# Gated delta-rule attention with a mixture of experts: the second norm and the root norm taken by tokens, and the gate sums taken in the router's product

### Which function is being tuned?

```python
x = L0_attn_x                                   # (32, 256, 128) float32: 8192 tokens
xn = _layernorm(x, axis=-1)                     # first norm, no weights, eps 1e-5
x = x + attn(xn) + ffn(xn)

def attn(x):                                    # x is xn
    h = _layernorm(x, ln1_g, ln1_b)             # second norm: mean, variance, then * g + b
    h = _rmsnorm(h, rms_in_w)                   # root norm: h * rsqrt(mean(h * h) + 1e-6) * w
    q = _causal_conv_silu(h @ Wq, conv_q_w)     # k and v likewise; q and k then get an l2 norm
    g = -jnp.exp(A_log) * softplus(h @ Wa + dt_bias)     # 4 columns
    beta = sigmoid(h @ Wb)                               # 4 columns
    o = _gated_delta_rule(q, k, v, g, beta)
    o = _rmsnorm(o, o_norm_w) * silu(h @ Wg)
    x = x + o @ Wo
    h2 = _layernorm(x, ln2_g, ln2_b)
    return gelu(h2 @ W2 + b2) + x

def ffn(x):                                     # x is xn: 2 shared experts, 16 routed ones, top 4
    probs = softmax(x @ router_w.T)             # 16 columns
    ...
```

### What does the change do?

The gain and bias of the second norm are now applied while tokens still lie in rows. Once at the start TensorE makes rows of the gain and bias, the same in every partition, and the product of the bias with the gate weights (`norm_rows`). In each round VectorE multiplies the normalised tokens by their scale and the gain, tile by tile (`scaled_h`, slot 5), and adds the bias (`shifted_h`, slot 6). ScalarE sums the squares of each token (`mean_squares`, slot 6), GpSimd takes the reciprocal root (`roots`, slot 7) and ScalarE multiplies by it in place (`root_norm`, slot 7); `normalise` moves from slot 5 to slot 4. TensorE then turns the finished tokens (`features_h`) where the mean-square product stood. That product, its Ln and Exp, the squares of features and the multiplication `new_hn` are gone. The 8 gate columns are appended to the router's 16, weighted with the gain; the product is then scaled and shifted by small vectors from GpSimd. The feature tile `hn` gets two buffers.

```diff
-        dense.extend((name, g, hf) for name in ("xnT", "xsT") for hf in range(2))
+        dense.extend(("xnT", g, hf) for hf in range(2))
...
-        dense.extend(("rms", g, hf) for hf in range(2))
+        dense.extend(("hnT", g, hf) for hf in range(2))
+    dense.append(("rows", 0))
...
-        small, keys = [("router", r), ("ab", r)], [("qkv", r, 1, hf) for hf in range(2)]
+        small, keys = [("router", r)], [("qkv", r, 1, hf) for hf in range(2)]
...
-            dense += [("rms", r + 1, hf) for hf in range(2)]
+            dense += [("hnT", r + 1, hf) for hf in range(2)]
...
-        wrout = sb("wrout", [P, E])
+        wrout = sb("wrout", [P, E + 2 * H])
...
-                sp.wait_ge(*full_of(g, "rms", 1))
+                sp.wait_ge(*full_of(g, "hnT", 1))
...
+            def roots(g):
+                n = [0]
+                def link(ins):
+                    n[0] += 1
+                    ins.then_inc(pool_r.sem, 1)
+                    pool.wait_ge(pool_r.sem, pool_r.at(g, n[0]))
+                pool.wait_ge(hms_ready.sem, hms_ready.at(g, 1))
+                if not g:
+                    pool.wait_ge(rows_ready.sem, 1)
+                rsqrt_into(rho[:, :], hms[:, :], rtmp[:, :], K_EPS, link).then_inc(rho_ready.sem, 1)
+                pool.wait_ge(rho_ready.sem, rho_ready.at(g, 1))
+                pool.tensor_tensor(zscale[:], rs2[:], rho[:], ALU.mult)
+                link(pool.tensor_tensor(zshift[:], bc_mid(b_ab[:, :], TILES), bc_last(rho[:, :], 2 * H), ALU.mult))
+                pool.tensor_tensor(zshift[:], zshift[:], bc_mid(rowb[:, 0:2 * H], TILES), ALU.add) \
+                    .then_inc(zscale_ready.sem, 1)
+                assert n[0] == pool_r.per, n
...
+                    if after is not None and c == 7:
+                        roots(after)
...
-            def normalise_again(g):
-                act.wait_ge(xn_ready.sem, xn_ready.at(g, 1))
+            def mean_squares(g):
+                act.wait_ge(h_ready.sem, h_ready.at(g, 1))
                 for t in range(TILES):
-                    ins = act.activation(xs[:, t, :], xn_[g % 3][:, t, :], ACT.Copy, scale=rs2[:, t:t + 1])
-                ins.then_inc(xs_ready.sem, 1)
-            def features(g):
+                    ins = act.activation(hn_[g % 2][:, t * P:(t + 1) * P], hx[:, t, :], ACT.Square, scale=P ** -0.5,
+                                         accum_out=hms[:, t:t + 1])
+                ins.then_inc(hms_ready.sem, 1)
+            def root_norm(g):
+                act.wait_ge(rho_ready.sem, rho_ready.at(g, 1))
+                for t in range(TILES):
+                    ins = act.activation(hx[:, t, :], hx[:, t, :], ACT.Copy, scale=rho[:, t:t + 1])
+                ins.then_inc(hx_ready.sem, 1)
+            def features(g, name, dst):
                 for hf in range(2):
-                    act.wait_ge(*full_of(g, "xnT", hf))
-                    act.activation(half(xnT_[g % 2], hf), bank(g, "xnT", hf), ACT.Copy) \
-                        .then_inc(emptied(g, "xnT", hf), 1)
-                for hf in range(2):
-                    act.wait_ge(*full_of(g, "xsT", hf))
-                    act.activation(half(hT, hf), bank(g, "xsT", hf), ACT.Identity,
-                                   scale=vecs[:, V_LN1G:V_LN1G + 1], bias=vecs[:, V_LN1B:V_LN1B + 1]) \
-                        .then_inc(emptied(g, "xsT", hf), 1)
-            def feature_squares(g):
-                for hf in range(2):
-                    act.wait_ge(*copied(g, "xsT", hf))
-                for hf in range(2):
-                    act.activation(half(xin_flat, hf), half(hT, hf), ACT.Square).then_inc(hsq_ready.sem, 1)
-            def rms(g):
+                    act.wait_ge(*full_of(g, name, hf))
+                    act.activation(half(dst, hf), bank(g, name, hf), ACT.Copy).then_inc(emptied(g, name, hf), 1)
+            def small_exps(g, link):
                 act.preload_act_table_set("natural_log_exp_and_others")
-                if g:
-                    act.wait_ge(inv_ready.sem, inv_ready.at(g - 1, 1))
-                for hf in range(2):
-                    act.wait_ge(*full_of(g, "rms", hf))
-                    act.activation(half(rl[:, 0, :], hf), bank(g, "rms", hf), ACT.Ln, bias=k_(K_EPS)) \
-                        .then_inc(emptied(g, "rms", hf), 1)
-                act.wait_ge(*copied(g, "rms", 0))
-                act.wait_ge(*copied(g, "rms", 1))
-                act.activation(rl[:, 0, :], rl[:, 0, :], ACT.Exp, scale=-0.5).then_inc(rms_ready.sem, 1)
-            def small_exps(g, link):
-                act.preload_act_table_set("natural_log_exp_and_others")
-                act.wait_ge(*copied(g, "router"))
-                act.activation(er[:], lsh[:], ACT.Exp).then_inc(er_ready.sem, 1)
-                act.wait_ge(*copied(g, "ab"))
+                act.wait_ge(er_shifted.sem, er_shifted.at(g, 1))
+                act.activation(er[:], er[:], ACT.Exp).then_inc(er_ready.sem, 1)
+                act.wait_ge(zab_ready.sem, zab_ready.at(g, 1))
...
-                if c == 5 and after is not None:
+                if c == 4 and after is not None:
                     normalise(after)
                 if c == 6 and after is not None:
-                    normalise_again(after)
+                    mean_squares(after)
+                if c == 7 and after is not None:
+                    root_norm(after)
...
-                    features(after)
+                    features(after, "xnT", xnT_[after % 2])
                 gelu(r, 16)
-                if after is not None:
-                    feature_squares(after)
                 gelu(r, 17)
                 if g is not None:
                     merge(g)
                 if after is not None:
-                    rms(after)
+                    features(after, "hnT", hn_[after % 2])
...
-                    logits = bank(g, "router")[:, 0:TILES * E].rearrange("p (t e) -> p t e", e=E)
+                    both = bank(g, "router")[:, 0:TILES * (E + 2 * H)].rearrange("p (t n) -> p t n", n=E + 2 * H)
+                    logits = both[:, :, 0:E]
                     dve.wait_ge(*full_of(g, "router"))
                     link(dve.tensor_reduce(lmax[:], logits, AX.X, ALU.max))
-                    dve.tensor_tensor(lsh[:], logits, bc_last(lmax[:, :], E), ALU.subtract) \
+                    dve.tensor_tensor(er[:], logits, bc_last(lmax[:, :], E), ALU.subtract) \
+                        .then_inc(er_shifted.sem, 1)
+                    dve.wait_ge(zscale_ready.sem, zscale_ready.at(g, 1))
+                    dve.tensor_tensor(zab[:], both[:, :, E:], bc_last(zscale[:, :], 2 * H), ALU.mult) \
                         .then_inc(emptied(g, "router"), 1)
-                    dve.wait_ge(*full_of(g, "ab"))
-                    dve.tensor_tensor(zab[:], bank(g, "ab")[:, 0:TILES * 2 * H].rearrange("p (t n) -> p t n", n=2 * H),
-                                      bc_mid(rowb[:, 0:2 * H], TILES), ALU.add).then_inc(emptied(g, "ab"), 1)
+                    dve.wait_ge(*copied(g, "router"))
+                    dve.tensor_tensor(zab[:], zab[:], zshift[:], ALU.add).then_inc(zab_ready.sem, 1)
                 if c == 1:
                     decay_and_beta(g, link)
                 if c == 2:
                     dve.wait_ge(*full_of(g, "columns"))
                     two = bank(g, "columns")[:, 0:2 * NCH].rearrange("p (k c) -> p k c", k=2)
-                    dve.tensor_tensor(mcum, bc_last(two[:, 0], C), bc_mid(cst[:, C_UPTO:C_UPTO + C], NCH), ALU.mult) \
+                    if g:
+                        dve.wait_ge(*full_of(g - 1, "ogate", 1, 1))
+                    dve.tensor_tensor(mcum(g), bc_last(two[:, 0], C), bc_mid(cst[:, C_UPTO:C_UPTO + C], NCH), ALU.mult) \
...
+                if c == 6 and after is not None:
+                    shifted_h(after)
...
+                if c == 5 and after is not None:
+                    scaled_h(after)
...
-            def new_hn(g):
-                dve.wait_ge(rms_ready.sem, rms_ready.at(g, 1))
-                dve.wait_ge(*copied(g, "xsT", 1))
-                if g:
-                    dve.wait_ge(*full_of(g - 1, "ogate", 1, 1))
-                dve.tensor_tensor(hn[:], hT[:], rl[:, 0, :], ALU.mult).then_inc(hn_ready.sem, 1)
+            def scaled_h(g):
+                dve.wait_ge(xn_ready.sem, xn_ready.at(g, 1))
+                for t in range(TILES):
+                    ins = dve.scalar_tensor_tensor(out=hx[:, t, :], in0=xn_[g % 3][:, t, :], scalar=rs2[:, t:t + 1],
+                                                   in1=g_row, op0=ALU.mult, op1=ALU.mult)
+                ins.then_inc(h_scaled.sem, 1)
+            def shifted_h(g):
+                dve.wait_ge(h_scaled.sem, h_scaled.at(g, 1))
+                dve.tensor_tensor(hx, hx, bc_mid(b_row[:, :], TILES), ALU.add).then_inc(h_ready.sem, 1)
+            def norm_rows():
+                dve.wait_ge(*full_of(0, "rows"))
+                dve.tensor_copy(g_row, bank(0, "rows")[:, 0:P])
```

(122 more changed lines are left out.)

### Where does the old version spend its time?

The page is one execution under the profiler, slowest core; times in us unless marked ns, Lnnn a source line. Parts: engine busy times, 40 slices in busy tenths (PEclk is TensorE's granted clock), DMA queues, the critical chain, the costliest instruction groups (busy, mean ns, idle before and its releaser), DMA issues.

```text
span 1003.0 us, 43171 instructions
## 1 busy us (share of the span) xinstructions
PE 867.2 (86%) x19304; PEld 608.3 (61%) x19376; DVE 719.6 (72%) x1811; ACT 602.7 (60%) x1071; POOL 302.4 (30%) x380
## 2 busy tenths in 40 slices
PE   2685898899989999899989999999989999887964
PEld 1353575566666666666666665666666666655752
DVE  1557486778779777878779777878779776875352
ACT  5664576476946586476946587476946587243322
POOL 1040014242334223342334223342334223242141
PEclk9788999999999999999999999999999999978996
DMA  3134031331144021431144021431144021430100
GB/s 107 43 87 116 14 86 47 85 89 34 55 109 120 14 86 41 121 81 35 54 106 123 14 80 40 121 87 34 55 103 125 14 58 41 121 87 13 34 25 21
DMA packets 116937, 68.38 MB, mean 68 GB/s; under 512 B 71952, under 2 KB 97808, under 8 KB 116752
## 3 DMA queue, kind: packets, MB, share of 16 engines
q1 hardware_dynamic: 116752, 65.62, 24.1%
HBM read 52.49 MB, written 13.11 MB: 65 GB/s over the span
## 4 chain that ended last, share of the span: by engine, by line
PE 51%; DVE 20%; ACT 14%; issue 7%; DMA 4%; POOL 1%; SPq 1%; POOLq 0%; ACTq 0%; DVEq 0%
PE ps L1307 19%; PE ps L1326 18%; PE ps L1467 7%; DVE conv L926 3%; DVE raw L1206 3%; DVE raw L1207 3%; ACT raw L828 2%; DMA rl<-scratch_a_dram 2%; PE ps L1526 2%; PE ps L1313 2%; ACT conv L648 2%; DMA scratch_a_dram<-raw 2%; DVE vtok L1123 2%; PE ps L1361 2%; DVE hid L1136 1%
## 5 line engine op out<-in xcount | busy, mean ns | idle before, releaser
L1467 PEld LDWEIGHTS ps<-wdown,hid 128*128 128x128 f32 x1152 | 154.7, 203 | 51.8 <-issue 35.6
L1467 PE MATMUL ps<-wdown,hid 128*128 128x128 f32 x1152 | 165.8, 291 | 8.7 <-DVE hid L1136 8.0
L1307 PE MATMUL ps<-xnT,wup 128*128 128x512 f32 x288 | 161.9, 645 | 9.6 <-ACT raw L838 5.5
L926 DVE SCALAR_TENSOR_TENSOR conv<-raw,vecs,conv 128x1024 f32<-128x1024 f32 x96 | 123.9, 1291 | 14.5 <-ACT conv L648 12.2
L552 POOL TENSOR_TENSOR og<-og,ogate 128x128 f32<-128x128 f32 x128 | 92.1, 741 | 138.4 <-DVE og L1167 128.9
L814 ACT ACTIVATE delta<-ps 128x256 f32<-128x256 f32 x64 | 24.3, 380 | 179.7 <-PE ps L1326 179.7
L522 POOL TENSOR_TENSOR omr<-oms,small 128x4 f32<-128x4 f32 x64 | 24.3, 379 | 349.7 <-DVE oms L1160 349.7
L1307 PE MATMUL ps<-hn,wproj 128*128 128x512 f32 x192 | 103.5, 658 | 6.4 <-DVE hn L1057 3.2
L1136 DVE TENSOR_TENSOR hid<-hid,gates 128x512 f32<-128x512 f32 x128 | 91.2, 719 | 20.5 <-ACT hid L801 19.5
L801 ACT ACTIVATE hid<-ps 128x512 f32<-128x512 f32 x144 | 80.9, 597 | 29.2 <-PE ps L1307 28.9
L523 POOL TENSOR_TENSOR orr<-omr,small 128x4 f32<-128x4 f32 x64 | 74.1, 1158 | 5.0
(11 more groups left out here) (153 smaller groups left out, 1803.8 us busy)
## 6 DMA issues: line engine op xcount, KB each, us to landing
gates<-scratch_gate_dram SPq DMA_DIRECT2D x256, 128.0 KB, 3.1
xin<-in_x_dram SPq DMA_DIRECT2D x8, 512.0 KB, 4.7
xres<-in_x_dram SPq DMA_DIRECT2D x8, 512.0 KB, 4.7
scratch_a_dram<-raw SPq DMA_DIRECT2D x8, 512.0 KB, 2.8
rl<-scratch_a_dram SPq DMA_DIRECT2D x32, 128.0 KB, 3.6
scratch_t_dram<-raw SPq DMA_DIRECT2D x8, 512.0 KB, 2.7
rl<-scratch_t_dram SPq DMA_DIRECT2D x32, 128.0 KB, 3.9
out_dram<-xres SPq DMA_DIRECT2D x8, 512.0 KB, 3.8
```

The lines of the kernel that those rows point to most:

```text
L926: ins = dve.scalar_tensor_tensor(out=cv, in0=raw[b4][:, :, i:i + T], scalar=w, in1=cv, op0=ALU.mult, op1=ALU.add)
L1307: pe.matmul(bank(g, *job), lhs, rhs, start=True, stop=True).then_inc(filled(g, *job), 1)
L1467: ins = pe.matmul(ps[:, BANK_Y, t * P:(t + 1) * P], h[:, t * P:(t + 1) * P], wdown[:, m, :], start=(m == 0 and t == 0), stop=(m == BLKS - ...
```

### How fast was the old version?

| what | value |
|---|---|
| time, median of 3 runs | 1008.83 us (1004.46 to 1012.81) |
| time of the profiled execution | 1004.91 us |
| its span | 1003.0 us |
| PE, matrix products | 867.2 us busy, 86% |
| DVE, VectorE | 719.6 us busy, 72% |
| ACT, ScalarE | 602.7 us busy, 60% |
| POOL, GpSimd | 302.4 us busy, 30% |
| chain that ended last | PE 51%, DVE 20%, ACT 14%, issue 7%, DMA 4% |
| granted TensorE clock, mean | 0.948 of full speed |

### What did the forecast say?

It took VectorE, with TensorE keeping step, to set the pace from slot 5 to slot 7; up to 7.6 us added less 3.2 saved, some 3 us after overlap, 7 times, gave 1008.8 + 21, about 1030 us, range 1001 to 1050.

### Faster or slower?

The kernel now needs 5.8% more time.

The changed kernel takes 1066.51 us (median of 4 runs, 1058.43 to 1072.12) where the kernel before took 1008.03 us in the same runs: the ratio is 1.058, with a 95% interval of 1.0529 to 1.0632. It is slower by some 58 us; the profiled execution took 1072.12 us, its span is 1069.7 us. A ratio and its interval count only the executions within 1.5% of the fastest one of the same kernel. The profiled execution is the slowest of the four and has the lowest mean granted clock (0.890; the others 0.895 to 0.904), so its trace shows somewhat more of the loss (66.7 us between the spans) than the medians do.

What follows compares the result with a forecast made beforehand.

Steps and rivals of the forecast that it cites:

- work added there is paid: Slot 5 to the end of slot 7: VectorE works without a gap and TensorE keeps step, so added VectorE work costs time.
- this hold: Slot 7, before the gelu: ScalarE waits for GpSimd's root, then does eight scalings of 2.43 us; about 4.2 us.
- 3.2 us saved: TensorE per round: gate product 1.95 us, about half the 1.98 us mean-square product, perhaps 0.4 us of a multiplication.
- up to 3.4 us added besides the hold: Per round: about 1 us for normalising in slot 4, on VectorE at least 1.2 us for gain and 1.22 us for bias.
- VectorE's additions: Per round: at least 1.2 us for the gain and 1.22 us for the bias, priced by a 1024-column multiplication.
- The transposes: On TensorE, in place of the mean-square product of 1.98 us: they give back about half of that saving.
- the 1 us for the earlier normalisation: Slot 4: normalising waits for the second root, and its eight operations hold back the delta copy by about 1 us.
- at most: Per round: up to 7.6 us added less 3.2 us saved gives a net loss of 4.4 us at most.
- the overlap that it expected: Per round: overlap leaves some 3 us of the 4.4 us net loss, 7 times.
- The other side: TensorE's queued work covers the waits; savings of about 2.9 us in 8 rounds give 986 us; faster by over 1%: 0.14.

### Why was the prediction right in its direction and wrong in its size?

The prediction said slower, by about 21 us to 1030 us, within 1001 to 1050. The kernel is slower by 58 us, at 1066.51 us.

**Right: where the change acts.** It said that from slot 5 on VectorE works without a gap and sets the pace, so that work added there is paid, and that ScalarE's wait for the new root with the multiplications behind it would hold the gelu, VectorE's next product, the turned inverse and the merges. It put this hold at 4.2 us; the trace shows 1.97 us of waiting and 2.44 us of multiplying, 4.4 us. Moving this one multiplication behind the last gelu of the round, with all else of the change left in, brought the kernel from a ratio of 1.058 to one of 1.011 in the four fastest of its ten executions (the median of all ten is 1033.1 us), and with two idle products on TensorE ahead of the first merge besides to 1.0125 in all four. So the hold, with what it sets off, is nearly all of the loss.

**Right: the savings and the other additions, nearly.** It counted 3.2 us saved and up to 3.4 us added besides the hold in each round. VectorE's additions measure 2.17 + 1.22 us, more than the 2.4 us that it took as the least; the transposes take 1.09 us where the mean-square product took 1.98 us. With the hold moved away, the stretch up to the turned inverse is 92.9 us against 92.0, and the merges (the 559 matmuls from the first merge of the inverse to its taking) take 14.6 us in the mean of the four rounds at the full clock, against 15.2. The two nearly cancel. Two terms had another cause or size than was said. The transposes were set against the saving as new work; they are old work, moved from ahead of the first merge, where their absence makes TensorE's idle stretch longer. And the 1 us for the earlier normalisation does not show: the delta copy that it was to hold back begins 2.80 us after the recurrence product of its slot, against 2.79 us before.

**Wrong: the sum priced TensorE's wait at its own length.** The step "7.6 us are added and 3.2 us saved: 4.4 us at most, of which I expect some 3 us" holds for a clock that stays up. The stretch to the turned inverse grew by 5.1 us; at the full clock the merges would have given back 0.6 us, and the net of 4.5 us is the prediction's "at most", with nothing of the overlap that it expected. On top of that the merges took 20.9 us in the mean in place of 14.6: TensorE was idle for 6.43 us ahead of them, and behind that its granted clock was at the lower of its two levels, 1.2 GHz, for all or part of them (0.50 to 0.86 of full speed over the stretch). That is 20.9 - 14.6 = 6.3 us a round, 38 us in six rounds and some 4 us in the round ahead of them, against about 25 us, of the 66.7 us between the two spans, for everything that the prediction did count. The sum had no term for the clock, and gave no reason for leaving it out; its "at most" was thus no bound at all.

**Shown, not only argued.** The main cause of the measured outcome is the 4.4 us by which ScalarE holds the gelu, and the half clock on TensorE that follows the idle stretch. The kernel before, with plain copies of 4.31 us put at the same place and nothing of the change, took 1064.3 us, and its rounds grew by 10.1 us, of which 5.0 us came behind the idle stretch, in products at the lower clock. The changed kernel with 9.6 us of idle products in the gap kept the clock at 1.00 in the merges of all six rounds and was faster, 1050.5 us, although it did more and began the merges later. Two sizes expected for the clock failed too. With the 9.6 us of idle products 1018 to 1034 us were expected, but they outlast the gap. With six idle products, which end 1.3 us before the merges, the time was 1049.0 us where some 1028 was expected, since in two of six rounds the clock fell nevertheless, inside the merges. So the long gap is shown as the cause of the low clock with which the merges begin; what makes the clock fall later inside them stays open.

The Trainium skill, page "TensorE: Matmul & The Clock Gate", section "HAM oscillation — how this bites in real kernels", tells of a gate that halves the array's clock behind idle stretches, again in every iteration of a loop where the array waits. By that rule the change would have been priced at two terms, the wait and the slow stretch behind it; the trace agrees in the kernel after, with TensorE idle for 6.43 us (3.65 in the first of them) and the product of 128x512 behind the first merge going from 1.12 to 2.08 us in all seven rounds that have this wait. The row that should have given the price stood in the trace before: the last full round had its merges at a granted clock of 0.53, in 21.9 us in place of 15.2, behind a stretch in which TensorE was busy only 3.80 of 7 us.

**The other side** was that TensorE had enough queued work to cover the waits, and would end near 986 us. It had none: in the 7 us before the first merge it was busy for 0.57 us.

### What carries over to other kernels?

When TensorE has little to do ahead of a wait, price the wait twice: its length, and the stretch behind it at half the clock, taken from a round of the same trace in which the clock was down. Taking work off TensorE and giving its neighbours a longer chain ahead of a common hand-over lost both ways here; put such a chain where the waiting engine has other work, even if the chain itself grows no shorter. On an in-order engine look at what a short operation stands in front of: here 2.44 us of multiplications, moved behind the last gelu of the round, took the ratio from 1.058 to 1.011 in the four fastest of ten executions.

### What was not expected of the hardware?

- A hold of 4.31 us on ScalarE cost 10.1 us a round in an otherwise unchanged kernel, half of it behind the idle stretch.
- Work without a purpose can shorten a kernel: 9.6 us of idle products in a gap of 6.4 us brought 1066.5 us to 1050.5 us.
- With a gap of some 2.3 us ahead of the merges the same kernel ran anywhere from 1012 to 1058 us in ten executions, at mean granted clocks of 0.947 to 0.873; with 0.66 us left it ran from 1009 to 1017 us in four.
- The clock can also fall in the middle of the merges: in the kernels that had 2.5 us or less of idle time ahead of the merges it fell there, in the rounds before the last, mostly behind halts of 0.8 to 1.7 us that the profile puts down to issue. The kernel before has no such halt of more than 0.5 us in its rounds 1 to 6. What makes these halts no run here shows.
- Eight products of 128x128 with a scalar per partition took VectorE 2.17 us, where one of 128x1024 takes 1.22 us.
